# A graph attention layer with feed-forward and two norms: first products on other PSUM banks, high-half picks first, calls in a new order

### What does this kernel compute?

```python
def gat(x, W, a):                       # W: [H,256,256], a: [H,512]
    Wh = einsum('bnf,hfo->bhno', x, W)
    e = leaky(f1[..., :, None] + f2[..., None, :])   # f1, f2 = Wh . a halves
    attn = softmax(where(adj > 0, e, -1e9))
    return einsum('bhnm,bhmo->bhno', attn, Wh)
h   = elu(gat(x, W_heads, a_heads))     # 4 heads, joined to 1024 columns
out = elu(gat(h, W_out, a_out))         # 1 head
y   = layernorm(relu(out @ w1 + b1) @ w2 + b2 + out) * gamma + beta
result = layernorm(x + y)
```

### Which lines change?

The first product of head h goes to PSUM bank 3, 0, 1, 2 instead of 0, 1, 2, 0, so its waits change. `a_spread` multiplies all high halves first and waits for the low halves only after them. The first attention product of head h waits for the copies of heads 0 to h+1 alone. Every filler product goes to bank 5, and one filler is gone. The calls of all four compute engines stand in a new order.

```diff
-        XW_BANKS = (0, 1, 2, 0)
+        XW_BANKS = (3, 0, 1, 2)
 # a_spread
                 pe.wait_ge(s_const_v, 3)
+                pe.wait_ge(arow_hi, 1)
+                for h in range(HD - 1):
+                    for w in range(2):
+                        j = h * 2 + w
+                        mm(ps[:, h, w * O:(w + 1) * O], pick[:, j:j + 1].broadcast_to([P, P]), a_hi, start=w == 0, stop=False)
                 pe.wait_ge(arow_lo, 1)
                 for h in range(HD - 1):
-                    for a in (a_hi, a_lo):
-                        for w in range(2):
...
+                    for w in range(2):
+                        j = h * 2 + w
+                        ins = mm(ps[:, h, w * O:(w + 1) * O], pick[:, j:j + 1].broadcast_to([P, P]), a_lo, start=False, stop=w == 1)
                     ins.then_inc(arow_done, 1)
 # score_terms
+                if TERM_BANKS[c] == XW_BANKS[0]:
+                    pe.wait_ge(xw_out, 1)
 # first_product
-                if h < HD - 1:
-                    pe.wait_ge(scorew_out, h + 1)
-                else:
-                    pe.wait_ge(xw_out, 1)
+                if h:
+                    pe.wait_ge(scorew_out, h)
 # first_attend
-                pe.wait_ge(xw_out, HD if h == 0 else h + 1)
+                pe.wait_ge(xw_out, min(h + 2, HD))
 # TensorE order, first part
             warm_early(1)
-            warm_scores(1)
-            warm_scores(1)
+            warm_early(1)
             warm_early(1)
             warm_early(1)
             a_spread()
             warm_early(1)
             warm_early(1)
             warm_early(1)
-            warm_scores(1)
+            warm_early(1)
             first_product(0)
...
             first_product(2)
-            warm_scores(1)
             score_terms(2)
...
-            first_attend(0, 1)
             first_attend(0, 0)
             first_attend(1, 0)
+            first_attend(0, 2)
+            first_attend(0, 1)
 # ScalarE order, first part
             w_high(2)
+            score_weights_copy()
+            xw_copy(0)
             w_high(3)
-            xw_copy(0)
-            score_weights_copy()
-            xw_copy(1)
             scores_low(0)
             wo_high(0)
             scores_low(1)
             exp_1(0)
             exp_1(1)
             x_high(1)
-            pt_copy()
+            xw_copy(1)
             xw_copy(2)
             wo_high(1)
+            wo_high(2)
+            pt_copy()
+            exp_1(2)
             xw_copy(3)
-            exp_1(2)
-            wo_high(2)
-            x_high(2)
+            wo_high(3)
 # VectorE order, first part
             split_a()
-            mask()
+            xt_low()
             score_weights_v(0)
-            xt_low()
             score_weights_v(1)
             score_weights_v(2)
+            mask()
 # GpSimd order, first part
             constants()
+            zeros()
             w_low(0)
             w_low(1)
             w_low(2)
+            wo_low(0)
             w_low(3)
-            wo_low(0)
-            zeros()
```

More of the change, by code:

```diff
@@ L365, in _ @@
             x_low(1)
+            wo_low(2)
             h_low(0, 0)
-            wo_low(2)
             h_low(0, 1)
+            wo_low(3)
+            less_max(3)
             h_low(0, 2)
-            less_max(3)
-            wo_low(3)
             h_low(0, 3)
@@ L377, in _ @@
             h_low(1, 2)
+            h_low(1, 3)
+            add_b2(0)
             x_low(3)
-            h_low(1, 3)
             h_low(2, 0)
-            add_b2(0)
             h_low(2, 1)
+            add_beta()
             h_low(2, 2)
-            add_beta()
+            inverse_1(0)
             h_low(2, 3)
-            inverse_1(0)
+            add_b2(1)
             h_low(3, 0)
-            add_b2(1)
             h_low(3, 1)
-            inverse_2(0)
             h_low(3, 2)
             h_low(3, 3)
+            inverse_2(0)
             inverse_1(1)
             add_b2(2)
+            add_b2(3)
             inverse_2(1)
-            add_b2(3)
             inverse_1(2)
@@ L591, in _ @@
             x_high(1)
-            pt_copy()
+            xw_copy(1)
             xw_copy(2)
             wo_high(1)
+            wo_high(2)
+            pt_copy()
+            exp_1(2)
             xw_copy(3)
-            exp_1(2)
-            wo_high(2)
-            x_high(2)
+            wo_high(3)
             h_exps(0, 0)
+            h_ramp(0, 0)
             h_exps(0, 1)
-            h_ramp(0, 0)
             pt_high(2, 0)
             pt_high(2, 1)
+            h_ramp(0, 1)
             h_high(0, 0)
             h_exps(0, 2)
-            h_ramp(0, 1)
+            h_high(0, 1)
             h_ramp(0, 2)
             h_exps(0, 3)
-            h_high(0, 1)
             h_ramp(0, 3)
@@ L612, in _ @@
             y_high(1, 0)
+            h_high(0, 3)
             y_high(1, 1)
-            wo_high(3)
-            h_high(0, 3)
+            x_high(2)
             exp_1(3)
-            x_high(3)
+            w_copy(0, 0)
             h_exps(1, 0)
             h_ramp(1, 0)
-            w_copy(0, 0)
+            pt_high(3, 0)
             w_copy(0, 1)
-            pt_high(3, 0)
+            h_high(1, 0)
+            h_exps(1, 1)
             pt_high(3, 1)
-            h_exps(1, 1)
-            h_high(1, 0)
+            h_exps(1, 2)
             h_ramp(1, 1)
-            h_exps(1, 2)
-            h_high(1, 1)
             h_ramp(1, 2)
             h_exps(1, 3)
+            h_high(1, 1)
+            h_ramp(1, 3)
+            y_high(2, 0)
+            h_high(1, 2)
+            h_high(1, 3)
             scores_2(0)
[L632 to L635, removed]
+            y_high(2, 1)
             exp_2(0)
-            y_high(2, 1)
+            exp_1(4)
             pt2_copy(0)
+            x_high(3)
             o_exps(0)
-            exp_1(4)
             h_exps(2, 0)
             h_ramp(2, 0)
+            h_exps(2, 1)
             ot_copy(0)
+            pt_high(4, 0)
+            w_copy(1, 1)
+            w_copy(1, 0)
             h_high(2, 0)
-            h_exps(2, 1)
-            w_copy(1, 0)
             h_ramp(2, 1)
             relu(0)
-            w_copy(1, 1)
+            pt_high(4, 1)
+            h_high(2, 1)
             h_exps(2, 2)
-            pt_high(4, 0)
             h_ramp(2, 2)
-            h_high(2, 1)
-            pt_high(4, 1)
+            h_exps(2, 3)
+            h_ramp(2, 3)
+            scores_2(1)
             h_high(2, 2)
-            h_exps(2, 3)
-            scores_2(1)
-            h_ramp(2, 3)
             exp_2(1)
@@ L662, in _ @@
             y_high(3, 1)
+            h_high(2, 3)
             o_exps(1)
-            h_high(2, 3)
+            ot_copy(1)
             h_exps(3, 0)
             h_ramp(3, 0)
+            w_copy(2, 0)
             h_exps(3, 1)
             h_ramp(3, 1)
-            w_copy(2, 0)
-            ot_copy(1)
+            h_high(3, 0)
+            w_copy(2, 1)
             h_exps(3, 2)
-            w_copy(2, 1)
             h_ramp(3, 2)
-            h_high(3, 0)
+            relu(1)
             h_high(3, 1)
-            relu(1)
             scores_2(2)
@@ L679, in _ @@
             exp_2(2)
+            h_high(3, 2)
             h_ramp(3, 3)
-            h_high(3, 2)
             pt2_copy(2)
@@ L685, in _ @@
             w_copy(3, 0)
-            norm_act(0)
             ot_copy(2)
+            scores_2(3)
             w_copy(3, 1)
-            scores_2(3)
             exp_2(3)
@@ L698, in _ @@
             o_exps(4)
+            norm_act(0)
             relu(3)
@@ L1002, in _ @@
             split_a()
-            mask()
+            xt_low()
             score_weights_v(0)
-            xt_low()
             score_weights_v(1)
             score_weights_v(2)
+            mask()
             f_copy(0)
             spread_f2(0)
+            spread_f2(1)
             f_copy(1)
-            spread_f2(1)
             spread_f2(2)
@@ L1017, in _ @@
             inverse_z1(0)
+            scale_1(0)
+            sums_1(1)
             leaky_1(2)
-            scale_1(0)
+            inverse_z1(1)
             maxima_1(2)
-            sums_1(1)
-            inverse_z1(1)
             scale_1(1)
@@ L1032, in _ @@
             pt_low(2, 1)
+            h_finish(0, 1)
             scores_1(3)
-            h_finish(0, 1)
+            leaky_1(3)
             h_finish(0, 2)
-            leaky_1(3)
             h_finish(0, 3)
@@ L1043, in _ @@
             scale_1(3)
+            score_sum_2(0, 0, 1)
             h_finish(1, 0)
             pt_low(3, 0)
+            score_sum_2(0, 0, 0)
+            score_sum_2(0, 1, 1)
             pt_low(3, 1)
[L1047 to L1050, removed]
             score_sum_2(0, 1, 0)
             spread_g2(0)
+            h_finish(1, 1)
+            h_finish(1, 2)
             scores_1(4)
-            h_finish(1, 2)
+            h_finish(1, 3)
+            y_low(2, 0)
+            maxima_2(0)
             leaky_1(4)
-            h_finish(1, 3)
+            y_low(2, 1)
```

(219 more changed lines are left out.)

### What did one profiled run look like?

How to read it: one execution, slowest core, us unless ns; L and a number is a source line. 1 busy time by engine, 2 the same in 40 slices (tenths; PEclk the granted TensorE clock), 3 DMA queues, 4 the chain that set the end, 5 groups by cost and what they waited for, 6 DMA issues and landing times. The chain is left out here.

```text
span 108.5 us, 2085 instructions; the slowest of 8 cores (106.4 to 108.5 us)
## 1 busy us (share of the span) xinstructions
PE 99.6 (92%) x702; PEld 91.7 (84%) x702; DVE 82.6 (76%) x247; ACT 79.2 (73%) x168; POOL 57.7 (53%) x51
## 2 busy tenths in 40 slices
PE   4999899999999999999999999999999999899600
PEld 4999776999699999799999999999999998669300
DVE  3594435987798778799693599794997789987991
ACT  4422516799998989899359989868798766838860
POOL 4223708329789899759502659953078771056000
PEclk9999958999999999999999999999999999999995
DMA  3979999995000000000000000000000002000025
GB/s 77 218 204 341 298 322 316 357 335 208 6 0 0 9 0 0 0 0 6 0 0 0 0 0 6 0 0 0 0 9 3 0 0 100 0 0 0 0 106 183
DMA packets 3194, 8.43 MB, mean 78 GB/s; under 512 B 360, under 2 KB 624, under 8 KB 2928
## 3 DMA queue, kind: packets, MB, share of 16 engines
q1 hardware_dynamic: 3168, 8.29, 24.3%
q10 hardware_dynamic: 16, 0.01, 0.0%
HBM read 7.25 MB, written 1.05 MB: 76 GB/s over the span
## 5 line engine op out<-in xcount | busy, mean ns | idle before, releaser
L327 POOL TENSOR_TENSOR h_lo<-h_full,h_hi 128x512 fp32r<-128x512 f32 x16 | 21.0, 1322 | 18.9 <-ACT h_hi L405 17.6
L1316 PE MATMUL ps<-Wo_hi,h_hi 128*128 128x256 f32 x64 | 17.0, 292 | 0.2 <-ACT h_hi L405 0.2
L1317 PE MATMUL ps<-Wo_lo,h_hi 128*128 128x256 f32 x64 | 16.3, 282 | 0.0
L1289 PE MATMUL ps<-Y_hi,W_hi 128*128 128x256 f32 x48 | 12.7, 293 | 0.0
L1316 PEld LDWEIGHTS ps<-Wo_hi,h_hi 128*128 128x128 f32 x64 | 12.1, 188 | 0.4 <-issue 0.4
L847 DVE SCALAR_TENSOR_TENSOR h_full<-h_full,ps 128x512 f32<-128x512 f32 x16 | 10.8, 684 | 2.0 <-ACT h_full L485 1.7
L1290 PE MATMUL ps<-Y_hi,W_lo 128*128 128x256 f32 x48 | 12.2, 281 | 0.0
L1317 PEld LDWEIGHTS ps<-Wo_lo,h_hi 128*128 128x128 f32 x64 | 12.1, 189 | 0.1
L1322 PE MATMUL ps<-Wo_hi,h_lo 128*128 128x256 f32 x64 | 11.8, 289 | 0.0
L480 ACT ACTIVATE h_full<-ps 128x512 f32<-128x512 f32 x16 | 9.4, 595 | 3.1 <-PE ps L1297 3.0
L485 ACT ACTIVATE h_full<-h_full,ones 128x512 f32<-128x512 f32 x16 | 11.4, 720 | 0.2
(11 more groups left out here) (141 smaller groups left out, 288.2 us busy)
## 6 DMA issues: line engine op xcount, KB each, us to landing
place_x<-in_x_nodes SPq DMA_DIRECT2D x3, 512.0 KB, 12.6
place_xT<-in_x_cols SPq DMA_DIRECT2D x4, 256.0 KB, 9.8
place_Wo<-in_W_out SPq DMA_DIRECT2D x1, 1024.0 KB, 11.0
xr<-in_x_rows SPq DMA_DIRECT2D x1, 1024.0 KB, 17.8
place_W<-in_W SPq DMA_DIRECT2D x3, 256.0 KB, 7.4
out<-xr SPq DMA_DIRECT2D x3, 256.0 KB, 2.0
w_sb<-in_w SPq DMA_DIRECT2D x1, 512.0 KB, 14.3
rows_sb<-in_rows SPq DMA_DIRECT2D x1, 384.0 KB, 15.1
```

The costliest lines, as they stand in the source:

```text
L327: g_.tensor_sub(h_lo[:, h], h_full[:, h], h_hi[:, h].bitcast(F32)).then_inc(h_lo_s, 1)
L1289: mm(place, W_hi[:, h, ft, o], Y_hi[:, ft, h], start=ft == 0 and ot == 0, stop=False)
L1316: mm(place, h_hi[:, h, n], Wo_hi[:, h * OT + i], start=h == 0 and i == 0, stop=False)
L1317: mm(place, h_hi[:, h, n], Wo_lo[:, h * OT + i], start=False, stop=False)
```

### How long did it take before?

| | |
|---|---|
| time, median of 2 runs | 109.67 us (109.08 to 110.26) |
| profiled execution, its own time | 110.4 us |
| its span, slowest core (core 5) | 108.5 us |
| spans of the other cores | 106.4 to 108.0 us |
| mean granted clock, cores 0 / 5 / 7 | 0.993 / 0.973 / 0.972 |
| busy in the span: PE, DVE, ACT, POOL | 99.6, 82.6, 79.2, 57.7 us |
| PE busy from 32 to 98 us (core 5) | 65.5 of 66 us |
| ScalarE idle before its attention copies at 21.43 us | 0.61 us |

### What did the forecast say?

TensorE was taken to bound the kernel, busy 65.5 of the 66 us from 32 to 98 us. The sum was 109.67 - 0.2 + 0.5 = 110.0, less 0.1: 109.9 us, range 108.2 to 111.2 us.

### What happened to the run time?

Run time went up by 0.86%.

| | before | changed |
|---|---|---|
| time, median | 110.12 us (26 runs) | 110.73 us (27 runs) |
| ratio to the kernel before | | 1.0086, 95% interval 1.0056 to 1.0115 |
| spans of the cores, profiled execution | 106.4 to 108.5 us | 107.7 to 110.2 us |
| median span, all cores of all runs | 106.5 us | 107.85 us |

A forecast was written before the change was run, and what follows sets the result against it.

The forecast's parts named there:

- TensorE reaches that wait sooner, not leaves it sooner: Front, ahead of the score terms: new bank, a's high halves first and earlier low half of x gain 0 us.
- A fixed middle: From 32 to 98 us: TensorE is busy 65.5 of 66 us at full clock, and the change removes no product there.
- The filler ahead of the third chunk's terms, -0.2 us: On TensorE at 19.88 to 20.10 us: this filler goes, which takes 0.2 us off.
- Later attention copies, +0.5 us: ScalarE, first attention block: two xw copies and two W_out halves go first, so attention products start perhaps 0.5 us later.
- The mask behind the third weight, 0 us: VectorE, front: the mask moves behind the third score weight, where VectorE waits anyway, for 0 us.
- 0.1 us off for the freer ScalarE later: After the first attention block: ScalarE has less to do, which takes 0.1 us off the sum.
- More of the cores should meet half clock: At the remaining dry spell near the score terms: more cores fall to half clock; the maximum over cores already pays it.

### Why the prediction came out as it did

The forecast was 109.9 us from 109.67 us, 0.2% slower, in a range of 108.2 to 111.2 us; the ratio measured was 1.0086 and the time 110.73 us. Side and range held, but the side by luck: the sum was a quarter of the loss, and the main cause was not in it. The main cause is a gap of 0.58 us in TensorE's warming products, opened by an earlier zeroing on GpSimd that blocks two casts of VectorE, and behind the gap a later rise of TensorE's clock.

- **The main cause, missed.** The prediction priced banks, the order of a's halves, the low half of x, the mask, a filler and ScalarE's copies, and never GpSimd's order. There the zeroing of two tiles moved ahead, against two casts of VectorE that grew from 0.17 and 0.22 us to 1.78 and 1.76 us. With the zeroing put back, the median core fell from 107.85 to 106.75 us (before: 106.5 us). The early zeroing alone, put into the kernel before, made it slower by a ratio of 1.0094 (1.006 to 1.0129); the whole change measured 1.0086. The Trainium skill has the rule in "SBUF — State Buffer", section "Who interferes with whom": a VectorE cast in a 2-port mode and a GpSimd instruction share one port pair, and the later one blocks fully. The trace agrees as far as it goes: both casts ended when the second zeroing did, at 3.6 us; it does not name the casts' mode.
- **"TensorE reaches that wait sooner, not leaves it sooner": the failed step.** TensorE was to be at the terms of the scores early, idle there for the third score weight, and so lose nothing. It came late: the first product started at 8.2 to 8.3 us instead of 7.0 to 7.9 us, the terms at 12.0 to 12.8 us instead of 11.3 to 12.0 us. The wait of which it was to take nothing off was gone: ahead of the terms TensorE had idled 0.24 to 0.45 us on five of the eight cores, and in the changed kernel on none.
- **The clock at the start, no term of the sum.** Among its warming products, ahead of the one that spreads a over the partitions, TensorE idled 0.58 us on every core, and the clock rose at 8.0 to 9.8 us instead of 4.5 to 7.2 us. The change had also taken out one filler (two products, 0.43 us) just there. With that filler back, and the casts as slow as ever, the clock rose at 4.8 to 8.0 us and the median core fell from 107.85 to 106.8 us. So it took both, the blocked casts and the missing filler; either one put right gave back over 1 us of the median core. "TensorE: Matmul & The Clock Gate" in the Trainium skill, section "What's actually happening", says that the default is the throttled state and activity releases it; that agrees with these rows.
- **A fixed middle: held.** From 32 to 98 us TensorE was busy 65.2 to 65.6 us on every core, and 65.4 to 65.5 us before.
- **The filler ahead of the third chunk's terms, -0.2 us: held.** Core 2's delay went from 0.74 us ahead of its place to 0.52 us at the next transposes. But two fillers were gone, and the other, at the start, had no term.
- **Later attention copies, +0.5 us: size held, as a stretch.** The way from those transposes to the first attention products grew by 0.49 us on core 2, and 0.29 us of it is idle time of TensorE. The trace makes the copies likely, as the four ended at 22.24 us and the products began at 22.34 us, but no run shows it: with the copies moved ahead, and two other calls put back, they met an unfinished zeroing and the kernel measured a ratio of 1.0162.
- **The mask behind the third weight, 0 us: held**; its two steps lie at 10.90 to 11.84 us, ahead of an idle stretch.
- **"0.1 us off for the freer ScalarE later": not seen.** Core 2's delay grew from 1.01 us at the first attention products to 1.26 us at the last products. Shortly before them TensorE waited 0.34 us for VectorE's minimum and maximum, behind one more small step of the norms. No run isolates its price.
- **"More of the cores should meet half clock": wrong.** Before, 7% of all core executions lay 1.2 us or more over the median core; with the zeroing early in the kernel before, none of 80, and in the changed kernel 2%. So the whole change costs a usual core 1.35 us and the slowest only some 0.95 us. That half clock made slow cores is seen for two in the profile of before (cores 5 and 7, a granted clock of 0.50 for 3.4 us between 13 and 17 us); why fewer cores stand out where the start is late was not tried. The idle time ahead of the terms, which the forecast had left in place, is gone there, and that fits.
- **Not foreseen either:** the near tie at 24 us. On one core in eight of the profile, GpSimd began its low half of x 0.02 us before VectorE's scaling of the attention, which then took 2.89 us instead of 0.69 us, and the core ended at 110.2 us. With a wait added that rules the tie out, and nothing else put back, the loss stayed (ratio 1.0138, median core 107.9 us).

With zeroing back and the tie ruled out, the rest of the change measured 1.0063 (1.002 to 1.0106), its median core 0.2 us over before. So the other parts gain nothing. Which of them costs that remainder is open. The ratios do not add up either: 1.0094 for the zeroing alone and 1.0063 for the rest are more than 1.0086 for the whole. The zeroing is thus shown as the cause on the median core and, in the kernel before, on the metric; that putting it back brings the changed kernel's slowest core down is not shown.

### What carries over to other kernels?

Read the order of every engine in a diff, the least busy one too: a call that is off the critical path can block one that is on it. Read it for fillers too: one that looks spare may be what covers a gap. Before moving a GpSimd instruction into an idle stretch, look which VectorE casts or two-input operations lie beside it, and keep those that start close to each other apart by more than their spread between cores. In the first microseconds, keep TensorE free of gaps: 0.58 us of idling cost the median core 1.05 us here, and a filler of 0.43 us won it back. And judge by the median core beside the slowest one, since the latter mixes a steady loss with rare events.

### What did the runs show of the hardware?

- A blocked cast waited through two GpSimd instructions in a row: with zeroings at 1.72 to 2.67 and 2.61 to 3.56 us, the casts queued at 1.8 us ended at 3.6 us. It got no turn between them.
- Which of VectorE's scaling and GpSimd's low half of x loses depends on some 0.02 us. With VectorE 0.03 us ahead it took 0.69 us and GpSimd's instruction 2.90 us; with GpSimd 0.02 us ahead, 2.89 and 2.36 us. "SBUF — State Buffer" in the Trainium skill says as much of a two-input VectorE instruction against a GpSimd instruction that reads SBUF, and that the order of issue decides.
- The column of granted clock reads 1.00 ahead of its first record, while the first product's pieces start 0.21 us apart on core 0 of the changed kernel, against 0.12 us once its clock is up at 9.8 us.
